# Attention rounds of a small ViT tower: bias product, rest-value mask, third head and one store of turned probabilities moved

**Profiler page.** One profiled execution on the slowest core, in us unless ns is written; L12 is line 12 of the kernel. 1 busy time (PEld: TensorE's weight loads), 2 busy tenths in 40 slices (PEclk: granted clock), 3 DMA queues, 4 the chain that ended last, 5 costly groups with the idle time before them and its releaser, 6 DMA issues. The chain is left out here.

```text
span 1023.5 us, 24488 instructions
## 1 busy us (share of the span) xinstructions
PE 930.8 (91%) x6928; PEld 833.2 (81%) x6928; DVE 671.1 (66%) x2493; ACT 649.9 (63%) x2228; POOL 648.8 (63%) x660
## 2 busy tenths in 40 slices
PE   6999959999999999999988964999998998999997
PEld 4878748888888888888877931899897998989987
DVE  1555556776777776667753667677676776777766
ACT  1333358888888888888873541566574665756665
POOL 1444447677777777776664445778676785776665
PEclk9999979999999999999996975999999999999999
DMA  9777234333333333333303000322332332323322
GB/s 335 250 242 241 69 104 152 115 106 106 107 106 107 106 115 113 122 122 111 106 2 132 1 6 21 123 110 111 127 124 96 126 107 107 130 97 125 126 96 93
DMA packets 30634, 120.21 MB, mean 117 GB/s; under 512 B 3578, under 2 KB 15098, under 8 KB 26106
## 3 DMA queue, kind: packets, MB, share of 16 engines
q1 hardware_dynamic: 28440, 113.05, 32.0%
q10 hardware_dynamic: 2018, 5.13, 1.3%
HBM read 112.56 MB, written 5.60 MB: 115 GB/s over the span
## 5 line engine op out<-in xcount | busy, mean ns | idle before, releaser
L1245 POOL TENSOR_TENSOR hidden_lo<-hidden,hidden_hi 128x384 fp32r<-128x384 f32 x216 | 238.2, 1103 | 116.6 <-ACT hidden_hi L1356 114.9
L750 ACT ACTIVATE probs<-probs,neg_max 128x144 f32<-128x144 f32 x576 | 230.6, 409 | 2.2 <-DVE neg_max L848 2.2
L1414 DVE TENSOR_TENSOR silu<-silu,gates 128x384 f32<-128x384 f32 x192 | 127.0, 662 | 90.6 <-ACT silu L1342 56.1
L848 DVE CUSTOM_DVE_ANT_0 probs<-attn_ps,bias 128x144 f32<-128x144 f32 x512 | 129.3, 299 | 47.3 <-PE attn_ps L654 31.8
L1342 ACT ACTIVATE silu<-g_ps 128x384 f32<-128x384 f32 x216 | 105.4, 488 | 83.2 <-PE g_ps L1284 82.1
L1356 ACT ACTIVATE hidden_hi<-hidden 128x384 fp32r<-128x384 f32 x216 | 113.3, 525 | 62.9 <-DVE hidden L1385 55.7
L654 PEld LDWEIGHTS attn_ps<-k_sb,y 128*128 128x128 f32 x1024 | 136.9, 191 | 6.6
L654 PE MATMUL attn_ps<-k_sb,y 128*128 128x144 f32 x1024 | 142.1, 287 | 0.0
L589 POOL TENSOR_TENSOR probs<-probs,inv_sum 128x1152 f32<-128x1152 f32 x64 | 135.2, 2113 | 0.0
L1385 DVE TENSOR_TENSOR hidden<-silu,u_ps 128x384 f32<-128x384 f32 x216 | 119.5, 553 | 16.3 <-PE u_ps L1284 2.5
L750 ACT ACTIVATION_READ_ACCUMULATOR probs<-probs,neg_max 128x1 f32 x576 | 112.6, 195 | 0.0
(11 more groups left out here) (177 smaller groups left out, 2138.3 us busy)
## 6 DMA issues: line engine op xcount, KB each, us to landing
bias<-cb_dram SPq DMA_DIRECT2D x32, 1152.0 KB
gates<-gates_dram SPq DMA_DIRECT2D x48, 768.0 KB, 4.2
patches<-xp SPq DMA_DIRECT2D x32, 858.0 KB, 4.5
bias_rest<-cb_dram SPq DMA_DIRECT2D x64, 72.0 KB
out<-resid ACTq DMA_DIRECT2D x6, 768.0 KB, 3.7
gu_raw<-egu_t SPq DMA_DIRECT2D x1, 2176.0 KB, 8.2
down_raw<-ed_t SPq DMA_DIRECT2D x1, 1088.0 KB, 10.4
cb_dram<-cb_sb SPq DMA_DIRECT2D x64, 4.5 KB
```

Source lines behind the costliest of these rows:

```text
L750: a = act.activation(probs[:, par, m, t, :], probs[:, par, m, t, :], ACT.Exp, bias=neg_max[:, par, m, t:t + 1], scale=-1.0, accum_out=row_ ...
L848: a = dve.tensor_tensor_reduce(probs[:, par, m, t, :], ps[:, 3 * m + g, bass.ts(t % 3, L)], bias[:, par, m, t, :] if t < H else bias_rest[ ...
L1245: pool.tensor_tensor(hidden_lo[:, s, :], hidden[:, s % 2, :], hidden_hi[:, s, :].bitcast(F32), ALU.subtract).then_inc(hidden_split, 1)
L1414: dve.tensor_tensor(silu[:, s % 2, :], silu[:, s % 2, :], gates[:, bass.ds(b + s * XC, XC)], ALU.mult).then_inc(gates_free if last else ga ...
```

**Old kernel.**

| what | before |
|---|---|
| median of 3 runs | 1027.28 us (1025.79 to 1028.79) |
| profiled execution, its own time | 1025.32 us |
| its span in the profile | 1023.5 us |
| busy in 150 to 490 us (340 us, attention): PE, DVE, ACT, POOL | 324.69, 236.48, 290.84, 249.06 us |
| granted TensorE clock in that stretch | 1.00 |
| one round, from copy of x_st at 300.83 us to the next at 313.06 us | 12.23 us |

**Task.**

```python
q = x @ Wq.T
k = x @ Wk.T
v = (x @ Wv.T).reshape(b, l, h, dh).transpose(0, 2, 1, 3)
scores = jnp.einsum('bld,hd,bsd->bhls', q, mixing, k)      # 8 heads share q and k
cb = jnp.einsum('bsd,hd->bhs', x, Wb)                      # key bias
probs = _softmax((scores + cb[:, :, None, :]) / scale)
ctx = jnp.einsum('bhls,bhsd->bhld', probs, v)
return ctx @ Wd.T + bd
```

**Modification.** The key bias product goes to the end of the round, into the free columns of PSUM bank 7 (they were in bank 6), and its copy and its way through DRAM go to the start of the next round, one pair ahead instead of two. `rest_values`, which masks the rest values, stands before the first maxima. The store (1, 0) goes from ScalarE to VectorE. The third head stands behind all of VectorE's stores.

```diff
-            T_BY_VECTOR = [(0, 0), (0, 2), (1, 1)]
+            T_BY_VECTOR = [(0, 0), (0, 2), (1, 0), (1, 1)]
 # SyncE, one_round
-                    if has(j, 0, PAIRS - 3):
-                        spread_bias(j + 2, par)
+                    if has(j, 1, PAIRS - 2):
+                        spread_bias(j + 1, 1 - par)
 # TensorE, key_bias
-                        mm = pe.matmul(ps[32 * m:32 * m + 32, 6, PAIR:PAIR + L], wb4[:, :],
+                        mm = pe.matmul(ps[32 * m:32 * m + 32, 7, PAIR:PAIR + L], wb4[:, :],
 # TensorE, project
                     pe.wait_ge(k_stored, min(j + 3, PAIRS))
+                    pe.wait_ge(cb_stored, min(j + 4, PAIRS))
 # TensorE, one_round
                         pe.wait_ge(v_stored, j + 1)
                         pe.wait_ge(v_rest_stored, j + 1)
-                        if has(j, 0, PAIRS - 3):
-                            key_bias(j + 2)
                         queries(j + 1)
...
                         for m in range(2):
                             context(j - 1, 1 - par, m)
+                    if has(j, 0, PAIRS - 3):
+                        pe.wait_ge(k_stored, j + 2)
+                        key_bias(j + 2)
 # ScalarE, one_round (store_cb reads bank 7 now)
                         store_context(j - 2, 1)
+                    if has(j, 1, PAIRS - 2):
+                        store_cb(j + 1)
...
-                        act.wait_ge(q_ready, j + 2)
-                        if has(j, 0, PAIRS - 3):
-                            store_cb(j + 2)
                         copy_q(j + 1)
...
                         store_t(act, j - 1, 0, 1)
-                        store_t(act, j - 1, 1, 0)
                         store_t(act, j - 1, 1, 2)
 # VectorE, one_round
+                        rest_values(j, par)
                         maxima(j, par, 0, 0)
-                        rest_values(j, par)
                         maxima(j, par, 0, 1)
...
                         store_t(dve, j - 1, 0, 0)
+                        store_t(dve, j - 1, 0, 2)
+                        store_t(dve, j - 1, 1, 0)
+                        store_t(dve, j - 1, 1, 1)
                     if has(j, 0, PAIRS - 2):
                         head(j + 1, 1 - par, 2)
-                    if has(j, 1, PAIRS):
-                        store_t(dve, j - 1, 0, 2)
-                        store_t(dve, j - 1, 1, 1)
```

More of the change, by code:

```diff
@@ L722, in _ @@
                 queries(0)
+                pe.wait_ge(cb_stored, 2)
                 keys(0)
@@ L769, in store_cb @@
                     act.wait_ge(cb_ready, p + 1)
-                    act.activation(cb_sb[:, :], ps[0:64, 6, PAIR:PAIR + L], ACT.Identity).then_inc(cb_stored, 1)
+                    act.activation(cb_sb[:, :], ps[0:64, 7, PAIR:PAIR + L], ACT.Identity).then_inc(cb_stored, 1)
                 def store_context(j, m):
@@ L808, in _ @@
                 store_cb(0)
-                act.wait_ge(q_ready, 1)
                 store_cb(1)
```

**Outcome.** Change in run time: -1.2%.

| what | before | after |
|---|---|---|
| median | 1028.03 us (1025.79 to 1030.82, 4 runs) | 1016.10 us (1013.81 to 1017.29, 4 runs) |
| ratio to before | | 0.988 (95% interval 0.9849 to 0.9911) |
| profiled execution, its own time / span | 1025.32 / 1023.5 us | 1016.04 / 1014.2 us |
| one round | 12.23 us | 11.84 us |
| first to last start of the values (31 rounds) | 378.9 us | 367.6 us |

The kernel got 11.9 us faster. The attention stage alone accounts for 11.3 us, since the values product (L627) starts from 141.3 to 520.2 us before and from 141.6 to 509.2 us after.

A forecast was written before the change was run, and what follows sets the result against it. The prediction took TensorE to bound the attention rounds; 31 rounds times 0.27 us won around the contexts gave 8.4 us, so 1019 us, with 1011 to 1030 us in 8 of 10 cases and chance 0.74 of faster.

The forecast's parts named there:

- TensorE bounds the rounds: Attention rounds: TensorE was taken as the bound, busy 324.69 of 340 us at full granted clock.
- The mask takes away the wait of 0.18 us: Before the key bias: masking ahead of the first maxima was to remove TensorE's 0.18 us wait for the masked values.
- TensorE's own work stays the same: Whole round: only TensorE's waits for VectorE could be won, at most 15 us over some 31 rounds.
- 0.48 us a round: TensorE's waits before the first context and the key bias, 3.0 and 1.8 us in ten rounds, claimed as the most winnable.
- some 0.2 us earlier: VectorE's chain from third-bank maxima to last store was to start this much sooner, its end staying about where it was.
- idle time of 0.81 us: VectorE's idle time before the third bank's maxima, forecast to swallow the first bank's maxima coming about 0.4 us later.
- net 0.17 us of store and head: VectorE's chain into the second context: the moved third head takes 0.51 us out, the new store puts 0.68 us in.
- slack of 0.28 us: Time between VectorE's last store and the second context's start before the change, claimed as part of what is won.
- the wait before the first context: TensorE's 0.30 us wait for VectorE's store of the rest, claimed as part of what is won.
- 0.2 to 0.3 us a round: Round's end: the forecast gain from slack before the second context and wait before the first; 0.27 us was used.
- ScalarE loses a store but is no longer the last to finish: Stores at the round's end: ScalarE was to give up a store of 0.59 us and no longer finish last.
- The forecast's way to a slower kernel: Later values copy delays mask, maxima and stores; second context waits 0.3 us longer, 9 us more, 1036 us; slower chance 0.18.

**Why the prediction's time was about right and its sum was not.**

The forecast was 8.4 us of gain and the measured one 11.9 us, inside the range, but it was put together from the wrong place, and that the time came out near is luck in part.

**Main cause.** In every attention round before the change TensorE, which works in a fixed order, stood between the projection and the queries, because it waited there for VectorE's masked values and then had the key bias product to do. With the mask ahead of the first maxima and the key bias at the round's end, the time from the start of the projection to the start of the queries fell from 1.20 to 0.49 us. With these two moves alone the kernel took 1015.2 us, against 1027.9 us before: the full gain. The mask is the larger part: alone it shortens the round by 0.25 us, the key bias alone by 0.17 us, both by 0.39 us. In the attention stage, counted from the first to the last start of the values product, these are 7.9, 4.6 and 10.9 us of 378.9.

**That TensorE bounds the rounds: right.** The moves that took waits or idle time out of its order shortened the round. Taking a store of 0.59 us from ScalarE did not: with that store given to VectorE and the third head behind VectorE's stores, and nothing else moved, the round stayed at 12.23 us.

**"The mask takes away the wait of 0.18 us" in front of the key bias: right mechanism, too small.** With the mask alone moved the key bias started 0.58 us after the projection and no longer 0.83 us, so 0.25 us sooner. The trace's idle time of 0.18 us counts from the modelled end of the product before. The Trainium skill, "Perfetto Trace Analysis", section "Tensor Engine Instruction (MATMUL, LD_WEIGHTS)", says that the profiler estimates a matmul's end and doesn't observe it; this trace fits that, as without the wait the key bias starts at 300.15 us, 0.07 us before the projection's modelled end (299.57 + 0.65 us).

**"TensorE's own work stays the same", so that 0.48 us a round is the most to be won: wrong.** The key bias has the same matmuls at the round's end, but there it costs 0.22 us (from the second context to the values, 0.88 to 1.10 us). Between projection and queries it took 0.46 us: from the start of the one to the start of the other it is 0.94 us with the mask alone moved, and 0.48 us with the key bias moved too. The key bias's weights are 32 columns wide, as the contexts' are, and the products around its old place have 128. Each step from 32 columns to 128 shows as a weight load (PEld) idle for 0.2 us with nothing to wait for: before, at the queries (L605) and at the values (L627); after, at the values alone. The step from 128 columns to 32 at the key bias (L616) showed as 0.4 us with the mask alone moved. In the waits of 190 to 312.3 us (total us, times, longest us), the first two lines are of the kernel before, the third of the one after, the last of the one with the mask alone moved:

```profile
PEld attn_ps L605 <- issue: 2.3, 10, 0.2
PEld attn_ps L627 <- issue: 2.2, 10, 0.2
...
PEld attn_ps L627 <- issue: 2.2, 10, 0.2
...
PEld attn_ps L616 <- issue: 4.2, 11, 0.4
```

The Trainium skill, "TensorEngine Tiling (Array Packing)", section "Key Properties", says that a change of tiling mode drains TensorE; these idle times fit that. No run changed the width of the weights alone, so that the width is the cause of the 0.24 us between the two places is argued and not shown. Against these gains stand 0.11 us a round at the keys, which came to wait for VectorE's sum of the residual. That 0.48 us was no bound shows with the store (1, 0) alone put back to ScalarE: the round fell by 0.73 us, from 12.23 to 11.50 us.

**VectorE's chain from the maxima of the third score bank to its last store starts "some 0.2 us earlier": too small.** Counted from the start of the last round's second context, these maxima began 6.06 us later before (304.82 less 310.99 - 12.23) and 5.48 us later after (299.66 less 306.02 - 11.84), so 0.58 us sooner. TensorE came to the last of their scores 0.59 us sooner by the same count (5.62 and 5.03 us), mainly by what the middle had lost. The maxima's idle time of 0.81 us was used up, as forecast. But the chain got a pause of 0.22 us in front of the second image's maxima, which now wait for TensorE, and so it lasts 6.26 us and no longer 5.89 us, which is more than the net 0.17 us of store and head.

**That the slack of 0.28 us behind VectorE's last store and the wait before the first context are what is won, "0.2 to 0.3 us a round": the step that failed.** Nothing was won there. The first context came 0.37 us sooner, since the third head no longer stood in front of its last store; the second came 0.36 us later behind the first, since VectorE's fourth store now ends just ahead of it. With the stores and the head moved alone the kernel took 1028.6 us against 1027.9 us. In that kernel VectorE's last store ended 11.26 us after the values' start, 0.18 us later than before, and the second context followed it by 0.10 us and no longer by 0.28 us: it stayed at 11.36 us. With the key bias and the mask moved as well it starts 10.74 us after the values, whether both the store and the head are moved or neither is. That the forecast's 0.27 us a round lay near the measured 0.39 us is luck, as these come from the middle.

**"ScalarE loses a store but is no longer the last to finish": the relief was worth nothing.** ScalarE has idle time just there, 0.67 us ahead of its last store in the changed kernel. With the store (1, 0) alone put back to it the kernel took 1003.7 us, so this part of the change costs 12.4 us, and the head's move is worth 11.5 us (1015.2 us with the key bias and the mask moved, 1003.7 us with the head moved too). The two cancel in the changed kernel. What the head's move is worth without the key bias and the mask, no run shows.

**The forecast's way to a slower kernel** was that the key bias copy, put ahead of the values' copy on ScalarE, makes the mask late. It did not: the first copy of the values starts 1.55 us after their product (307.12 to 308.67 us), and 1.51 us before (299.63 to 301.14 us). VectorE waits 0.32 us for the values' copy in front of the mask, but it waits 0.46 us there with the mask alone moved, too, where the key bias copy stayed in its place. The maxima's idle time took this wait, and TensorE never waits for the mask.

**What to carry to other kernels.**

On an engine with a fixed order, split the round by the starts of its instructions and ask of each section what it waits for; a change with several parts is the sum of these sections, and equal and opposite parts hide in it: here 12.4 us lost beside 11.5 us won. A store should go to the engine that idles while the consumer waits, not to the one whose chain ends last, however full the other looks on average. It is worth trying to put small products beside products of the same weight width: here the place made 0.24 us a round.

**What the runs showed of the hardware that was not expected.**

- The same key bias product (weights 32 columns wide) took 0.46 us of TensorE's order between products of 128-column weights and 0.22 us behind contexts of 32-column weights. Place and width changed together.
- VectorE's copy of x_st takes 294 ns in the median before and 485 ns after. Before, it starts just behind an instruction of GpSimd; after, it starts while GpSimd's `last_rest` runs, and ends 0.15 us after that:

```profile
308.26 0.40 POOL L592 TENSOR_TENSOR last_rest<-rest,head_of 128x128 f32<-128x128 f32 x1
308.32 0.49 DVE L822 TENSOR_SCALAR x_st<-xn 128x256 f32<-128x256 f32 x1 [1.98 <-PE attn_ps L630]
```

In the five kernels where the copy starts well inside an instruction of GpSimd, it ends 0.14 to 0.16 us after that instruction in every round read from 190 to 430 us, however long it overlaps: with 0.15 us of overlap it takes 0.30 us, with 0.34 us it takes 0.48 us. So it behaves as if it waited for GpSimd to end; why is not shown. It costs nothing in the changed kernel, since VectorE then waits for ScalarE's copy of the values.
